# Two bias rows leave TensorE's accumulation groups, and the pieces between the scores are placed anew

## The edit

lin2's bias is added once, on GpSimd, to the row ln1_b; GpSimd then adds that row to y1 in a pass of its own behind the pass with the gain. ffn2's bias, times the router's weight, is added to x1 by VectorE in four instructions ahead of the output. The two setups with the selector and the split rows are gone. The router's products are issued in four pieces rather than two, and lin2's pieces (F) of groups 2, 4 and 6 stand in groups 1, 3 and 5, beside the projections.

```diff
         PLACES = {(gr, at): w for gr, at, *w in (
-            (0, 0, "F", 2), (0, 1, "F", 3), (1, 0, "Q", 2), (1, 1, "Q", 3), (0, 2, "F", 4), (3, 0, "Q", 4),
-            (3, 1, "Q", 5), (2, 2, "F", 5), (4, 2, "F", 6), (5, 0, "Q", 6), (5, 1, "Q", 7), (6, 2, "F", 7),
+            (0, 0, "F", 2), (0, 1, "F", 3), (0, 2, "F", 4), (1, 0, "Q", 2), (1, 1, "Q", 3), (1, 2, "F", 5),
+            (3, 0, "Q", 4), (3, 1, "Q", 5), (3, 2, "F", 6), (5, 0, "Q", 6), (5, 1, "Q", 7), (5, 2, "F", 7),
             (7, 0, "V", 0), (7, 1, "V", 1), (7, 2, "F", 8), (8, 2, "F", 9), (9, 0, "V", 2), (9, 1, "V", 3),
             (9, 2, "F", 10), (10, 2, "F", 11), (11, 0, "N", 0), (11, 1, "F", 12), (11, 2, "F", 13), (12, 0, "N", 1),
-            (13, 0, "F", 14), (13, 2, "R", 0), (14, 0, "R", 1), (14, 2, "F", 15))}
-        SPLIT_AT = (0, 2, 4, 7, 9, 11)
+            (13, 0, "R", 0), (13, 1, "F", 14), (13, 2, "R", 1), (14, 0, "R", 2), (14, 2, "R", 3), (15, 0, "F", 15))}
+        SPLIT_AT = (0, 2, 4, 6, 9, 11)
...
-            def bias_row(dst, n, stop):
-
-                return pe.matmul(dst, sel[:, n, :], rows_s[:], start=False, stop=stop, skip_group_check=True)
...
-                        mm = pe.matmul(dst, slot(k, a)[:, at], w[:, b, k, :],
-                                       start=(k == 0 and c == 0 and (a, b) == HL[0]), stop=False, skip_group_check=True)
-                    if k == FT - 1:
-                        mm = bias_row(dst, n_bias, stop=(c == 1))
+                        mm = pe.matmul(dst, slot(k, a)[:, at], w[:, b, k, :], start=(k == 0 and c == 0 and (a, b) == HL[0]),
+                                       stop=(k == FT - 1 and c == 1 and (a, b) == HL[-1]), skip_group_check=True)
...
-                    for n in range(2 * part, 2 * part + 2):
+                    for n in range(part, part + 1):
...
+                def bias_x1():
+
+                    dve.wait_ge(s_rq, 3 * (o + 1))
+                    dve.wait_ge(s_xc, 2 * (o + 1))
+                    carrier(dve)
+                    for c in range(CH):
+                        dve.scalar_tensor_tensor(x1[:, c, :], gains[:, 6, :], wsum[:, c:c + 1], x1[:, c, :], ALU.mult,
+                                                 ALU.add).then_inc(s_xb, 1)
+
                 def output(pr):
+                    dve.wait_ge(s_xb, 4 * o + 2 * pr + 2)
                     dve.wait_ge(s_n2, 8 * (o + 1))
...
                 if old:
+                    bias_x1()
                     output(0)
                     output(1)
...
+            pool.tensor_tensor(gains[:, 1, :], gains[:, 1, :], lin2_row, ALU.add).then_inc(s_shift, 1)
...
                     pool.tensor_tensor(at, at, gains[:, 0:1, :].to_broadcast([P, 2, D]), ALU.mult).then_inc(s_yg, 1)
+                    pool.wait_ge(s_yg, 2 * m + pr + 1)
+                    pool.tensor_tensor(at, at, gains[:, 1:2, :].to_broadcast([P, 2, D]), ALU.add).then_inc(s_yb, 1)
```

More of the change, by code:

```diff
@@ L22, in reached, with build @@
         eng.wait_ge(sem, count)
-def build(nc, x, wqk, wv, wo, w1, w2, f1, f2, wr, bqk, bl1, bf1, rows, shift, gb, ln1c, ident_in, masks_in, out):
+def build(nc, x, wqk, wv, wo, w1, w2, f1, f2, wr, bqk, bl1, bf1, lin2_bias, gb, ln1c, ident_in, out):
     B, S, D = x.shape
@@ L62, in build @@
         ln1_c = sb("ln1_c", [P, 2, KT])
[L64 to L67, removed]
+        gains = sb("gains", [P, 7, D])
         ident = sb("ident", [P, P])
@@ L82, in build @@
         nT = xT
-        rows_raw = ares[:, 0, :]
-        shift_raw = ares[0:2, 1, :]
-        rows_hi = xT[:, 0, 0, 0:D]
+        lin2_row = ares[:, 1, :]
         qst = sb("qst", [P, H // 2, S], F32R)
@@ L136, in build @@
         s_wlo = sem("weights_lo")
-        s_rows = sem("bias_rows_split")
-        s_zero = sem("rows_zeroed")
+        s_shift = sem("lin2_bias_added_to_shift")
+        s_zero = sem("values_zeroed")
         s_kzero = sem("key_slots_zeroed")
@@ L178, in build @@
         s_yg = sem("y1_gain_applied")
+        s_yb = sem("y1_shift_and_lin2_bias_added")
         s_wg = sem("w1_gain_applied")
@@ L184, in build @@
         s_xc = sem("x1_copied")
+        s_xb = sem("x1_bias_added")
         s_x1 = sem("x1_ready")
@@ L264, in build @@
         NW = len(early)
-        N_LOADS = NW + 9
+        N_LOADS = NW + 7
         def carrier(eng):
@@ L337, in _ @@
             sp.dma_start(ident[:], ident_in).then_inc(s_w, 16)
[L338 to L341, removed]
+            sp.dma_start(lin2_row, lin2_bias.unsqueeze(0).to_broadcast([P, D])).then_inc(s_w, 16)
             sp.dma_start(bl1_c[:], bl1).then_inc(s_w, 16)
@@ L344, in _ @@
             sp.dma_start(ln1_c[:], ln1c).then_inc(s_w, 16)
-            sp.dma_start(gains[:], gb.unsqueeze(0).to_broadcast([P, 5, D])).then_inc(s_w, 16)
+            sp.dma_start(gains[:], gb.unsqueeze(0).to_broadcast([P, 7, D])).then_inc(s_w, 16)
             for n in (0, 3, 4, 5, 6, 7, 1, 2):
@@ L435, in _ @@
             pe.wait_ge(s_wlo, NW)
-            pe.wait_ge(s_rows, 2)
             pe.wait_ge(s_const, 1)
             pe.wait_ge(s_kzero, 2)
-            def bias_row(dst, n, stop):
-                return pe.matmul(dst, sel[:, n, :], rows_s[:], start=False, stop=stop, skip_group_check=True)
             def transposes(bank, src):
@@ L469, in feature_major, with from_slot @@
                 return mm
-            def from_slot(k, pr, w, n_bias, slot):
+            def from_slot(k, pr, w, slot):
                 for c in range(2):
@@ L563, in lin2 @@
                         pe.wait_ge(s_o, 4 * (i - 3) + 2 * pr + 2)
-                    mm = from_slot(k, pr, W2, 0, lin2_slot)
+                    mm = from_slot(k, pr, W2, lin2_slot)
                     if pr == 1:
@@ L588, in router @@
                                                start=(kt == 0 and a == 0), stop=(kt == 1 and a == 1))
-                    if part == 1:
+                    if part == CH - 1:
                         mm.then_inc(s_rt, 1)
@@ L639, in ffn2 @@
                             pe.wait_ge(s_o, 4 * o)
-                        mm = from_slot(k, pr, F2, 1, hs2)
+                        mm = from_slot(k, pr, F2, hs2)
                     mm.then_inc(s_n2, 1)
@@ L894, in _ @@
         def _(dve):
-            dve.memset(rows_raw, 0.0).then_inc(s_zero, 1)
             dve.memset(vpad[:], 0.0).then_inc(s_zero, 1)
-            dve.wait_ge(s_zero, 2)
             dve.wait_ge(s_w, 16 * N_LOADS)
-            for n in range(2):
-                dve.tensor_scalar(sel[:, n, :], ident[:], 0.0, masks[:, n + 1:n + 2], ALU.mult, ALU.add)
             q_cols = x1[:].rearrange("p c d -> p (c d)").rearrange("p (k n) -> p k n", k=KT)[:, :, 0:D]
@@ L905, in _ @@
             dve.tensor_scalar(early[2][0], early[2][0], 1.0 / math.sqrt(S), None, ALU.mult).then_inc(s_scaled, 1)
-            dve.tensor_tensor(rows_raw[0:2, :], rows_raw[0:2, :], shift_raw, ALU.add).then_inc(s_scaled, 1)
-            dve.wait_ge(s_scaled, 4)
-            dve.tensor_copy(rows_hi, rows_raw).then_inc(s_rows, 1)
+            dve.wait_ge(s_scaled, 3)
             def part_of(w, part):
@@ L918, in _ @@
                 dve.tensor_tensor(part_of(w, 1), raw, part_of(w, 0).bitcast(F32), ALU.subtract).then_inc(s_wlo, 1)
-            dve.wait_ge(s_rows, 1)
-            dve.scalar_tensor_tensor(rows_s[:], rows_hi.bitcast(F32), masks[:, 0:1], rows_raw, ALU.mult,
-                                     ALU.add).then_inc(s_rows, 1)
             dve.wait_ge(s_wlo, NW)
@@ L1039, in body @@
                             n_lo(n)
-                        if kind == "R" and n == 1 and old:
+                        if kind == "R" and n == CH - 1 and old:
                             router_logits()
@@ L1065, in add_lin2 @@
                     dve.wait_ge(s_f2, 8 * (m + 1))
-                    dve.wait_ge(s_yg, 2 * m + pr + 1)
+                    dve.wait_ge(s_yb, 2 * m + pr + 1)
                     carrier(dve)
@@ L1139, in body @@
                 if prv:
-                    affine(2, m, 0, z, 1, s_ga)
-                    affine(2, m, 1, z, 1, s_ga)
+                    affine(2, m, 0, z, 2, s_ga)
+                    affine(2, m, 1, z, 2, s_ga)
                     scale2(0)
@@ L1200, in _ @@
             pool.wait_ge(s_w, 16 * N_LOADS)
-            pool.wait_ge(s_rows, 2)
+            pool.tensor_tensor(gains[:, 1, :], gains[:, 1, :], lin2_row, ALU.add).then_inc(s_shift, 1)
             pool.memset(veps[:], 1.0).then_inc(s_const, 1)
@@ L1307, in shift_x @@
                     at = xr[:, 2 * pr:2 * pr + 2, :]
-                    pool.tensor_tensor(at, at, gains[:, 2:3, :].to_broadcast([P, 2, D]), ALU.add).then_inc(s_xs, 1)
+                    pool.tensor_tensor(at, at, gains[:, 3:4, :].to_broadcast([P, 2, D]), ALU.add).then_inc(s_xs, 1)
                 def shift_v(pr):
@@ L1319, in shift_v @@
                     pool.tensor_tensor(at, raw_v(i, pr).rearrange("p (c d) -> p c d", c=2),
-                                       gains[:, 4:5, :].to_broadcast([P, 2, D]), ALU.add).then_inc(s_v, 1)
```

(17 more changed lines are left out.)

## What the kernel has to compute

```python
for each x of 32, [512, 256]:
    n = layernorm(x)
    q, k, v = n @ in_proj.T + in_proj_b                 # 16 heads of 16
    a = gelu(softmax(q k^T / 4, over the queries) v) / sqrt(512)
    y = layernorm(n + a @ out_w.T + out_b) * ln1_g + ln1_b
    f = gelu(y @ lin1_w.T + lin1_b) @ lin2_w.T + lin2_b          # 1024 wide
    x = x + layernorm(y + f) * ln2_g + ln2_b
    n = layernorm(x)
    w = sum of the renormalized top 2 of softmax(n @ router_w)   # 8 experts
    x = x + w * (gelu(n @ ffn_w1 + ffn_b1) @ ffn_w2 + ffn_b2)    # 1024 wide
```

## Where the time went without the edit

| | |
|---|---|
| time, median of 3 | 3198.7 us (3196.9 to 3200.87) |
| the profiled execution: its time, its span | 3200.05 us, 3198.1 us |
| PE, busy | 3091.7 us (97%), 19616 products |
| DVE, busy | 2377.8 us (74%) |
| ACT, busy | 2285.0 us (71%) |
| POOL, busy | 2005.7 us (63%) |
| chain of waits, share by engine | PE 79%, ACT 6%, issue 5%, DVE 2% |
| granted TensorE clock, mean | 0.987 of full speed |

### Profiler output for the unedited kernel

How to read it: one execution, slowest core, us unless ns; L and a number is a source line. 1 busy time by engine, 2 the same in 40 slices (tenths; PEclk the granted TensorE clock), 3 DMA queues, 4 the chain that set the end, 5 groups by cost and what they waited for, 6 DMA issues and landing times.

```text
span 3198.1 us, 69824 instructions
## 1 busy us (share of the span) xinstructions
PE 3091.7 (97%) x19616; PEld 2320.6 (73%) x19616; DVE 2377.8 (74%) x4979; ACT 2285.0 (71%) x5442; POOL 2005.7 (63%) x2619
## 2 busy tenths in 40 slices
PE   5889999999999999999999999999999999999998
PEld 3557777777777777677777777777777777777777
DVE  4668777778777778777778777778777778777763
ACT  3667877667877667877667877667877767877663
POOL 4766666666666666666666666666666666666653
PEclk8889999999999999999999999999999999999999
DMA  6333433233333233433233433233433233432200
GB/s 190 80 89 93 106 86 82 78 82 92 105 85 79 81 83 92 105 85 75 81 86 92 105 85 76 77 89 92 105 85 74 81 88 92 105 85 65 68 21 21
DMA packets 171255, 275.20 MB, mean 86 GB/s; under 512 B 13878, under 2 KB 63164, under 8 KB 171196
## 3 DMA queue, kind: packets, MB, share of 16 engines
q1 hardware_dynamic: 171196, 274.48, 32.9%
HBM read 173.76 MB, written 100.66 MB: 86 GB/s over the span
## 4 chain that ended last, share of the span: by engine, by line
PE 79%; ACT 6%; issue 5%; DVE 2%; POOL 0%; ACTq 0%; DVEq 0%; POOLq 0%
PE bl L478 18%; PE score L467 17%; PE pv L529 14%; PE score L513 12%; ACT E L798 6%; PE ql L467 5%; PE ql L457 4%; PE pv L467 3%; PE ql L587 2%; DVE negmax L978 2%; PE pv L457 1%; PE ql L449 1%; PE bl L449 1%; PE bl L442 1%; ACT aT L761 1%
## 5 line engine op out<-in xcount | busy, mean ns | idle before, releaser
L978 DVE TENSOR_REDUCE negmax<-score 128x1 f32<-128x512 f32 x2048 | 1294.0, 683 | 286.9 <-PE score L513 283.3
L798 ACT ACTIVATE E<-score,negmax 128x512 f32<-128x512 f32 x2048 | 1388.7, 689 | 131.7 <-DVE negmax L978 76.0
L513 PE MATMUL score<-qst,kst 128*128 128x512 f32 x2048 | 744.9, 423 | 35.7 <-ACT E L798 32.1
L1286 POOL TENSOR_TENSOR rZ<-Z,minus_c 128x4 f32<-128x4 f32 x480 | 485.5, 1011 | 353.4 <-ACT E L798 347.3
L513 PEld LDWEIGHTS score<-qst,kst 128*128 128x128 f32 x2048 | 357.9, 189 | 328.2 <-ACT E L798 246.3
L529 PE MATMUL pv<-E,vpad 128*32 128x512 f32 x4096 | 502.9, 608 | 5.5 <-DVE vpad L987 2.9
L478 PEld LDWEIGHTS bl<-W,hs 128*128 128x128 f32 x3072 | 435.0, 189 | 40.9 <-POOL hs L1267 6.1
L478 PE MATMUL bl<-W,hs 128*128 128x256 f32 x3072 | 449.9, 282 | 5.1 <-POOL hs L1267 5.1
L798 ACT ACTIVATION_READ_ACCUMULATOR E<-score,negmax 128x1 f32 x2048 | 417.2, 204 | 0.0
L467 PE MATMUL score<-xT,F 128*128 128x512 f32 x1536 | 373.5, 399 | 0.0
L467 PEld LDWEIGHTS score<-xT,F 128*128 128x128 f32 x1536 | 285.3, 189 | 90.0 <-issue 25.2
(11 more groups left out here) (140 smaller groups left out, 4608.9 us busy)
## 6 DMA issues: line engine op xcount, KB each, us to landing
qst<-q_scratch SPq DMA_DIRECT2D x256, 256.0 KB, 6.1
kst<-k_scratch SPq DMA_DIRECT2D x256, 256.0 KB, 4.1
k_scratch<-aT SPq DMA_DIRECT2D x192, 256.0 KB
q_scratch<-aT SPq DMA_DIRECT2D x128, 256.0 KB
xin<-in_x SPq DMA_DIRECT2D x32, 512.0 KB, 3.5
xr<-in_x SPq DMA_DIRECT2D x32, 512.0 KB, 3.6
out<-x SPq DMA_DIRECT2D x64, 256.0 KB, 2.2
g<-in_f SPq DMA_DIRECT2D x4, 512.0 KB, 6.8
```

The source lines that it names most:

```text
L513: pe.matmul(SB[j][:], kst[:, par, j, sc * P:(sc + 1) * P], qst[:, 4 * half + j, :], start=True, stop=True).then_inc(s_score, 1)
L798: act.activation(E[:, t % ES, :], SB[t % 4][:], ACT.Exp, bias=negmax[:, t:t + 1], accum_out=Z[:, t // 4, t % 4:t % 4 + 1]).then_inc(s_exp, 1)
L978: dve.tensor_reduce(negmax[:, t:t + 1], SB[t % 4][:], AX.X, ALU.max, negate=True).then_inc(s_max, 1)
L1286: pool.tensor_tensor(rZ[:, gr % 2, :], Z[:, gr, :], minus_c[:], ALU.pow).then_inc(s_rz, 1)
```

## A guess before measuring

The prediction took TensorE to set the end, with ScalarE near balance among the scores. From 3198.7 us it took 27 for bias products and 3 for new places, about 3169 us, with 3148 to 3186 to hold 8 times in 10.

## Timing with the edit

New time over old: 0.9857, so faster.

The kernel after takes 3152.83 us (median of 4, 3150.61 to 3155.99) against 3198.76 us of the kernel before (median of 4, 3196.9 to 3200.87): a ratio of 0.9857, 95% interval 0.9844 to 0.9869, or 46 us less. The forecast was 3169 us, range 3148 to 3186.

The account below looks back on a forecast made before the run.

Parts of the forecast that it names:

- the eight bias products: Four of ffn2 in the dense stretch, four of lin2 ending the scores; 0.12 us each, 31 us over 32 sequences, 27 counted.
- seven of eight on the path: Two products in lin2's piece 14 stand where the chain partly runs through ScalarE, so 27 us counted, not 31.
- the size of the two parts: Bias products off TensorE's chain, 27 us, and new places in the early groups, 3 us, subtracted from 3198.7 us.
- why the new places help: Early groups: lin2's piece comes behind the projection, not between `pv` and it, where ScalarE waits; 0.1 us a turn, 3 us.
- The rival that didn't win: Groups 1 and 3: GpSimd passes delay `pv` or lin2's piece 6 by 1.3 us a turn, 42 us, about 3211; slower: 0.05.

## Looking back

### Why the forecast had the direction and the range, and missed a third of the gain

**The main cause.** The change made the kernel 46 us faster, 3198.8 to 3152.8 us, by two independent causes. About 29 us (27 to 29 at equal addresses) are the work itself: bias products off TensorE together with the new places. About 17 us come from something that the diff does without saying: by dropping a 12-byte tile, `masks`, it lets every large tile start 32 bytes lower in SBUF. With the kernel before left as it was and that one tile declared last, so that the others stand where they stand after the change, it took 3181.1 us against 3198.1, 17 us less; with the changed kernel and one unused tile in front, so that they stand where they stood before, it took 3171.1 us against 3152.8, 18 us more (17 if each is taken against the kernel before measured beside it). ffn1's 36 products in a block follow: 8.60 us at the old address, 8.46 at the new, under either code.

**What was right: the eight bias products.** The forecast took 0.12 us for each of eight products a turn, seven of eight on the path, 27 us, and 3 us for the places, 30 in all. At equal addresses the change measured 27 to 29 us. Against the kernel with the new places alone (3196.96 us), taking the products out as well gave 3171.06 us, 26 us less: 0.92 us a turn, 0.24 at lin2's piece 15 (the last of the 16 pieces that lin2 is cut into), 0.25 in the group before it and 0.44 in the dense stretch, so with the new places nearly all eight count.

**What was right by luck: the size of the two parts.** The forecast added the parts as if each stood for itself. They don't. With the bias products taken out at the old places the kernel took 3192.08 us, 8 us less than the 3200.0 us of the kernel before beside it; with the new places alone 3196.96 us, 3 us less; the two together, at the same addresses, 3171.06 us, 29 us less. Eighteen of the 29 us exist only with both. Two things in the traces make most of it, 0.25 us a turn each, 16 us in 32 turns. First, at the old places the two products of lin2's piece 14 gave nothing: the path goes through an exponential there, and groups 13 and 14 kept their length. At the new places the same two gave 0.25 us a turn (group 14, 3.41 to 3.16 us). Second, GpSimd's two passes made TensorE wait in group 5 at the old places (4.44 for 4.16 us). At the new ones lin2's piece 6 stands ahead of that `pv` block (the products that accumulate the attention's output), TensorE reaches it some 0.7 us later (groups 0 to 4 take 16.5 us for 15.8), and only 0.03 us of the wait is left. That the later arrival is what hides it was not tried by itself. The last 2 us of the 18 may be the clock: with the products out at the old places the ten runs had mean granted clocks of 0.983 (3199 us) to 0.988 (3186 us), against 0.986 to 0.988 of the kernel before.

**A step that failed: why the new places help.** The forecast said that they save 0.1 us a turn in the early groups, since a projection would end sooner and ScalarE wait less. Groups 0 to 8 take 29.55 us before, 29.52 with the new places alone and 29.49 after: nothing to speak of. That the new places alone then gave 3 us, the number that was forecast, is luck, and 3 us are barely clear of the noise. The wait did leave the chain, and another took its place. The chain of waits of the kernel after, an early pair of groups:

```profile
1281.86 1.85 PE pv L517 x16
1283.71 0.44 PE score L501
...
1284.18 0.70 DVE negmax L955
...
1285.49 0.20 ACT E L786
...
1285.74 0.51 PE score L501
```

Behind each `pv` block the way now leads through one maximum and one exponential; groups 3 and 4 together take 6.47 us where they took 6.48. What the places bring instead is TensorE's clock. Before, it was at half for part of group 15 in six turns of the trace, 1.63 us each, 9.8 us. Such stretches are in all three traces of kernels with the old places and the bias products (6, 5 and 7 of them) and in that with the bias products out (3), and in none of the four with the new places, whatever the addresses and the bias rows. So the places are the cause. But the kernel keeps only a part of the 9.8 us: with the new places alone group 14 and the dense stretch grew by 4 us, and in every trace the clock is at half again for a while behind the last scores, for longer in that of the kernel after (the 126 us from the last ffn1 on had a granted clock of 0.91, the same 123 us before 0.95). In the new order the router's products stand in blocks of four, and lin2's piece 14, six full products, follows the wait for an exponential rather than preceding it. Which of the two matters was not tried. By the Trainium skill, "TensorE: Matmul & The Clock Gate", section "What's actually happening", the clock is at 1.2 GHz unless activity of the array releases it. The traces fit that in so far as the order of the work decides the level; the profile's busy share doesn't tell it, for the windows with the half clock have PE busy 7.00 of 7.00 us at a granted clock of 0.76.

**What was missing: the address.** No term of the sum, and no rival, spoke of where tiles stand. The range of 3148 to 3186 us held the time because it was wide, not because this was foreseen. The prediction priced what the diff does to instructions, and took every instruction that stays at its old price.

**The rival that didn't win.** The strongest way to a slower kernel was that GpSimd's passes would delay `pv` or lin2's piece 6, 42 us. The mechanism is real: it cost about 0.28 us a turn, in group 5, in the kernel with the bias products out and the old places, 8 to 9 us. It was over-priced since it delays one `pv` block by a part of one pass, and the new places hid nearly all of that.

### What to carry to other kernels

Before a change is credited with its gain, run it once with the addresses of the large tiles held, by an unused tile in the place of what was removed, and once the old code at the new addresses; where TensorE is the limit, a shift of 32 bytes was worth more than half as much here as the work that was taken out. A product taken off TensorE is worth its time only where the path runs through TensorE, so price it place by place, and expect removal and placement to need each other. Look at the granted clock turn by turn: a loss in one turn of five hides in a mean of 0.987.

### What the runs showed of the hardware that was not expected

- The distance between the starts of equal fp32 products (128x128 weights, 512 columns) changes with where the tiles stand: in ffn1's block a mean of 232.1 to 232.5 ns with xT, the moving tile, at 119744, 236.3 to 236.4 at 119776, 235.5 to 235.6 at 119808, the weights unmoved, the clock granted in full. 119744 is 64 over a multiple of 128 bytes, but three addresses don't make a rule, and since all tiles behind `masks` moved together, it may as well be the distance to another tile, or to what the other engines read and write meanwhile; these were not told apart. The sixteen `pv` products took 1.854 us at all three.
- By the Trainium skill, "TensorE: Matmul & The Clock Gate", section "Wait — 56ns, not 53.3ns?", back-to-back products of 512 columns start 215.7 ns apart on a warm array. None of the traces here comes down to that in ffn1's block (226 ns at the least as a mean over the turns); the measured 232 to 236 ns decide. The Trainium skill's "SBUF — State Buffer", section "Operand start alignment", gives the start of an operand as a matter of what is allowed and says that nothing was timed; here the address has a price, about 17 us of 3198.
- TensorE's clock fell to half in a stretch in which the engine counts as busy throughout (7.00 of 7.00 us), and did so in every fourth to seventh turn of the kernel before, whose turns are alike.
